# A four-layer graph network on one core: TensorE's block numbers loaded one turn ahead in two edge loops

## The chip, the cores and the metric

One NeuronCore of a Trainium2 chip runs the whole program in one launch. The metric is the device time of one execution in microseconds (us); several executions are timed and their median is compared. One further execution is profiled, and all rows below are of that one.

## What is computed

N = 3,125 nodes with 128 features and E = 50,000 edges sorted by their target go through four graph layers with a residual around each (a gated convolution in three passes, a relational attention, a typed attention with eight heads, and a message-passing layer). The change touches the last loop of the second and of the third layer. Both add up, for each target node, weighted rows of its edges:

```python
# relational attention, for each relation r
attn = e_exp / (e_sum[tgt] + 1e-10)
weighted = jnp.where(mask[:, None], Vn[src] * attn[:, None], 0.0)
h_prime = h_prime + jax.ops.segment_sum(weighted, tgt, num_segments=num_nodes)
# typed attention
ex = jnp.exp(scores - smax[dst])
den = jax.ops.segment_sum(ex, dst, num_segments=N)
w = ex / (den[dst] + 1e-10)
agg = jax.ops.segment_sum(V[src] * w[..., None], dst, num_segments=N)
```

## The kernel before

**Tiles and batches.** Edges are laid out in 416 tiles of 128 slots, so that all edges of a tile have their target in one block of 128 nodes (25 blocks). Four tiles are a batch (B = 4), which makes NB = 104 batches. Which block a tile belongs to is data: the table `nb` in SBUF holds the block numbers, and `blocks_of` (L289 to L295) loads the four of a batch into registers of one engine. Its cost on TensorE is, in the loops, one register operation for the address (recorded as FUSED_REGOPS of L291) and one TENSOR_LOAD of L291. The matmuls of the batch then take their address from these registers, each after a register operation of its own.

**Loops and slots.** `run` writes software pipelines: a list of (lag, body) for one engine, and in turn i the body with lag g works on batch i - g. Four turns make one pass of a hardware loop; the place of a turn in it, 0 to 3, is called a slot here. The first 12 turns and the last ones are written out. Each engine has its own `run` over the same batches, and they meet by semaphores that count batches.

**The last relational loop** ("att"; L2160 to L2186). In a turn, TensorE does `att_sums` for batch i - 8 (four fp32 matmuls of one-hot rows with value rows, L2180, adding into PSUM), two bf16 matmuls that only keep the engine busy (L2155), `att_lookups` for batch i - 3 (four small matmuls that fetch the softmax terms of the target nodes, L2167), and one more busy matmul. Its loop has 14 passes (turns 12 to 67); turns 68 to 111 are written out (`tail=STAY`) and are called the tail here. The last lookups are in turn 106. The lookups of two batches share a PSUM bank. VectorE (DVE) multiplies both at once (`mraw`), and only then may TensorE write the bank again; the even batch's lookup waits for that, which falls in slots 1 and 3:

```python
# DVE, pair_logits
dve.wait_ge(qa["node"], t.n + 1)
...
ch_w.step(tt(pick2[:, u]..., got, own, ALU.mult))
yield
ch_w.done()
dve.sem_inc(qa["picked"], 1)
# TensorE, att_lookups
pe.wait_ge(qa["onehotT"], t.n + 1)
if t.h == 0 and t.late(2):
    pe.wait_ge(qa["picked"], t.i)
blocks = blocks_of(pe, PE, t)
```

Before that product DVE makes `ohT` for a later batch (L1299), and it waits with it until TensorE has done the lookups of the turn.

**The second typed loop** ("trB"; L2304 to L2328). In a turn, TensorE does `tr_into` for batch i - 6 (eight fp32 matmuls, L2320 and L2321), five busy matmuls, `tr_lookups` for batch i - 3 (L2310), and four busy matmuls. `tr_into` waits for DVE's `messages` (L869, `msg<-ring,msg`), `tr_lookups` for `picked` of the batch before (DVE's reduction L1492). Its loop has 23 passes.

In both loops a turn has two calls of `blocks_of` on TensorE: one ahead of the sums and one ahead of the lookups.

Of the kernel before, what the change touches and what calls it, by code (L numbers as in the profile page):

```python
# [22 lines left out]
DVE, PE = mybir.EngineType.DVE, mybir.EngineType.PE  # L23
# [41 lines left out]
def build(nc, a, out):  # L65
    ctx = ExitStack()
    with ctx:
# [111 lines left out]
        class Join:  # L179

            def __init__(self, eng):
                self.eng, self.n = eng, 0
# [106 lines left out]
        def blocks_of(eng, which, t):  # L289

            _, values = nc.values_load_multi_w_load_instructions(  # L291
                nb[0:1, bass.ds(t.k * B, B)], engines=[which], min_val=0, max_val=NBLK - 1,
                skip_runtime_bounds_check_because="nb counts the blocks that end at or before a tile, cut at NBLK - 1")
            return values

        class Sems:

# [68 lines left out]
        def staying(k):  # L366

            o = (k - KEPT) * B * D if k < NB - DEEP else (k - NB + DEEP) * B * D
            return (aren if k < NB - DEEP else HA)[:, o:o + B * D].rearrange("p (j d) -> p j d", j=B)
# [492 lines left out]
        def _(dve):  # L862
# [141 lines left out]
            def accumulate(q, t, dst, src, op=ALU.add):  # L1004

                blocks = blocks_of(dve, DVE, t)
                for j in range(B):
                    if t.late(1) or j:
                        dve.wait_ge(q["acc"], t.n * B + j)
                    o = dst(blocks[j])  # L1010
                    tt(o, o, src(j), op).then_inc(q["acc"], 1)
                    yield
# [270 lines left out]
            for b0 in range(0, NBLK, 5):  # L1283
                _, at = nc.values_load_multi_w_load_instructions(
                    last[0:1, b0:b0 + 5], engines=[DVE], min_val=0, max_val=NT - 1,
                    skip_runtime_bounds_check_because="last counts tiles less one, and is cut at 0")
                for i in range(5):
                    ch(V.tensor_copy(MR[:, b0 + i, :], FD[:, :, bass.ds(at[i], 1)].rearrange("p c a -> p (c a)")))
# [619 lines left out]
        def _(pe):  # L1908
# [189 lines left out]
            def lookups(t):  # L2098
                pe.wait_ge(ql["onehotT"], t.n + 1)
                if t.late(2):  # L2100
                    pe.wait_ge(ql["picked"], t.n * B - B)
                    pe.wait_ge(ql["q_copied"], t.n - 1)
                blocks = blocks_of(pe, PE, t)
                for j in range(B):
                    by_src, by_dst = (oT[:, t.h, w, j * P:(j + 1) * P] for w in range(2))
                    for i in range(3):
                        M.matmul(ps[:, 5 + t.h, j * NCODE:(j + 1) * NCODE], by_src, KP[:, i, :], start=(i == 0), stop=(i == 2))
                    ins = M.matmul(ps[:, 4 + 3 * t.h, j * 3 * NREL:(j + 1) * 3 * NREL], by_dst,
                                   QP[:, bass.ds(blocks[j], 1), :, :].rearrange("p a i r -> p (a i r)"), start=True, stop=True)
                ins.then_inc(ql["node"], 1)  # L2110
# [42 lines left out]
            def keep_busy(n, w):  # L2153
                for _ in range(n):
                    M.matmul(ps[:, 6, 512 - w:512], iota_b[:, :], KP[:, :, :].rearrange("p i c -> p (i c)")[:, 0:w], start=False, stop=False)  # L2155

            def busy_after(n, w):
                return lambda t: keep_busy(n, w)

            def att_lookups(t):  # L2160
                pe.wait_ge(qa["onehotT"], t.n + 1)
                if t.h == 0 and t.late(2):
                    pe.wait_ge(qa["picked"], t.i)
                blocks = blocks_of(pe, PE, t)
                for j in range(B):
                    o = (t.h * B + j) * 6 * NREL
                    ins = M.matmul(ps[:, 7, o:o + 6 * NREL], oT[:, t.h, 0, j * P:(j + 1) * P],  # L2167
                                   MRP[:, bass.ds(blocks[j], 1), :, :, :].rearrange("p a c i r -> p (a c i r)"), start=True, stop=True)
                ins.then_inc(qa["node"], 1)

            def att_sums(t):
                pe.wait_ge(qa["onehot"], t.n + 1)
                stays = isinstance(t.k, int) and t.k >= KEPT
                if stays:
                    pe.wait_ge(qa.gath[t.s4], t.u * (16 * B) + 16 * B)
                else:
                    pe.wait_ge(rel_in[t.s4], t.u * 16 + 16)
                blocks = blocks_of(pe, PE, t)
                for j in range(B):
                    ins = M.matmul(psf[:, bass.ds(blocks[j] * D, D)], oh[:, t.s4, j, :],  # L2180
                                   staying(t.k)[:, j, :] if stays else ring[:, t.s4, j, 0:D], start=False, stop=False)
                ins.then_inc(qa["sums"], 1)
                keep_busy(2, 368)
            keep_busy(14, 368)
            run(pe, [(8, att_sums), (3, att_lookups), (8, busy_after(1, 368))], tail=STAY)
            for z in range(7):  # L2186
                ins = M.matmul(ps[:, z, :], zero_b, any_b, start=False, stop=True)
# [126 lines left out]
            def tr_into(t):  # L2314
                pe.wait_ge(qt["onehot"], t.n + 1)
                pe.wait_ge(qt["messages"], t.n + 1)
                pe.sem_inc(pe_go, 1)
                blocks = blocks_of(pe, PE, t)
                for j in range(B):
                    M.matmul(psf[:, bass.ds(blocks[j] * D, D)], oh[:, t.s4, j, :], msg[:, t.s4, j, 0:D], start=False, stop=False)  # L2320
                    ins = M.matmul(psf[:, bass.ds(blocks[j] * NHEAD + NPAD, NHEAD)], oh[:, t.s4, j, :], msg[:, t.s4, j, D:W2N],  # L2321
                                   start=False, stop=False)
                ins.then_inc(qt["sums"], 1)
                keep_busy(5, 176)
            keep_busy(14, 176)
            run(pe, [(6, tr_into), (3, tr_lookups), (6, busy_after(4, 176))])
            for z in range(7):
                ins = M.matmul(ps[:, z, :], zero_b, any_b, start=False, stop=True)  # L2328
# [130 lines left out]
```

## Time and profile before

| | us |
|---|---|
| median of 3 executions | 4722.01 (4713.43 to 4728.32) |
| the profiled execution, its own time | 4720.9 |
| its span | 4719.2 |
| relational loop with its tail, by TensorE's sums | 2771.2 to 3015.6 |
| typed loop, by TensorE's sums | 3683.8 to 4003.2 |

The three stretches of rows 2 are the relational loop, its tail, and the typed loop.

The profile names engines PE (TensorE's matmuls), PEld (its weight loads), DVE, ACT, POOL (GpSimd) and SP; a name with q behind it (PEldq) is the instruction sequencer of that engine, which reads the program in order, does register work itself and hands matmuls to the engine. "Idle before" is time in which an engine stood still ahead of an instruction, with what ended it; "issue" there means that the profile shows no semaphore as the cause.

### The profile page before, as it was taken

The page shows a single profiled execution, that of the slowest core. Times are in us where ns is not written, and L with a number is a line of the kernel's source. Part 1 is how long each engine was busy: PE and PEld are TensorE (multiplying, and loading weights), DVE is VectorE, ACT ScalarE, POOL GpSimd, SP SyncE. Part 2 cuts the span into 40 slices and gives each one's busy share as a digit, 9 for nine tenths or more (in the row PEclk, how much of TensorE's full clock was granted, in tenths as well). Part 3 has the DMA queues.
Part 4 walks back from the last instruction along what each step waited for, and adds up shares of the span by engine and source line. Part 5 has one row for each costly group of instructions (what it writes and reads, how often), then busy time and mean ns, then how long its engine had stood idle before and what let it go on. Part 6 is the DMA issues. An engine that isn't in the chain of part 4 may idle for free.

```text
span 4719.2 us, 84827 instructions
## 1 busy us (share of the span) xinstructions
PE 3031.3 (64%) x20660; PEld 2625.6 (56%) x20661; DVE 2728.5 (58%) x8099; ACT 719.9 (15%) x1742; POOL 2811.9 (60%) x2911
## 2 busy tenths in 40 slices
PE   0000088887677767777575547777777888667776
PEld 0000078886567656676453336556666788566665
DVE  5200078886444444444699966646666666655554
ACT  1000022222111111111121035510000000411111
POOL 2777767774777747777147777237777000077773
PEclk9999999997555565555698579875555899878887
DMA  6333355554322232222265256376667443033333
GB/s 227 77 94 78 77 152 160 158 160 83 102 78 80 79 62 80 78 79 79 36 186 140 86 170 174 57 211 185 186 186 171 124 128 106 15 92 92 91 92 52
DMA packets 620485, 538.16 MB, mean 114 GB/s; under 512 B 234870, under 2 KB 517075, under 8 KB 620243
## 3 DMA queue, kind: packets, MB, share of 16 engines
q0 software_dynamic: 99328, 211.51, 18.8%
q1 hardware_dynamic: 380306, 223.96, 16.4%
q10 hardware_dynamic: 140736, 101.37, 7.6%
q8 instruction: 47, 0.77, 0.1%
q14 instruction: 68, 0.55, 0.0%
HBM read 394.47 MB, written 142.07 MB: 114 GB/s over the span
## 4 chain that ended last, share of the span: by engine, by line
POOL 39%; issue 20%; PE 18%; DVE 9%; DMA 9%; SPq 1%; DVEq 1%; ACT 1%; PEldq 0%; POOLq 0%; ACTq 0%; PEld 0%
POOL ring L823 29%; POOL arena L853 6%; POOL slot_records L809 5%; PE ps L2320 3%; PE ps L2155 3%; DMA arena<-in_edge_attr 3%; PE ps L2180 2%; DMA ring<-table_gine,idx 1%; DMA arena<-table_keys_values,idx 1%; DVE arena L869 1%; DVE msg L1213 1%; DMA slot_values<-arena 1%; PE ps L2321 1%; DMA slot_records<-arena,slotr 1%; DVE oh L869 1%
## 5 line engine op out<-in xcount | busy, mean ns | idle before, releaser
L823 POOL DMA_INDIRECT ring<-table_gine,idx x1248 | 1177.8, 944 | 495.6 <-issue 373.6
L823 POOL DMA_INDIRECT ring<-table_msg,idx x416 | 395.7, 951 | 605.3 <-DMA table_msg<-arena 478.9
L869 DVE TENSOR_TENSOR mraw<-ps,ring 128x512 f32<-128x512 f32 x416 | 287.5, 691 | 703.2 <-DMA ring<-table_gine,idx 477.1
L2005 PE MATMUL ps<-oh,msg 128*128 128x128 f32 x1664 | 421.5, 433 | 274.5 <-DVE HA L869 191.1
L869 DVE TENSOR_TENSOR HA<-HA,ps 128x128 f32 (+1 forms) x1664 | 476.2, 286 | 181.2 <-DVE HA L869 146.1
L1972 PE MATMUL ps<-wt,ear 65*128 65x128 f32 x2496 | 514.3, 374 | 90.5 <-DVE mraw L869 73.7
L853 POOL DMA_INDIRECT arena<-table_keys_values,idx x416 | 395.9, 952 | 268.4 <-DVEq L189 141.9
L2005 PEld LDWEIGHTS ps<-oh,msg 128*128 128x128 f32 x1664 | 362.8, 321 | 332.9 <-DVE HA L869 304.0
L1972 PEld LDWEIGHTS ps<-wt,ear 65*128 65x128 f32 x2496 | 476.2, 283 | 110.5 <-DVE mraw L869 76.6
L809 POOL DMA_INDIRECT slot_records<-arena,slotr x400 | 385.7, 964 | 207.8 <-issue 120.7
L844 POOL DMA_INDIRECT HA<-table_rel,idx x320 | 356.3, 1113 | 234.7 <-DMA table_rel<-arena 137.5
L1659 ACT ACTIVATE msg<-mraw 128x512 f32<-128x512 f32 x416 | 261.9, 630 | 1483.6 <-DVE mraw L869 973.4
L1982 PE MATMUL ps<-ident,small 128*128 128x128 f32 x416 | 67.9, 287 | 559.1 <-DVEq L1037 559.1
L1982 PEld LDWEIGHTS ps<-ident,small 128*128 128x128 f32 x416 | 53.3, 162 | 559.5 <-issue 558.2
L1962 PE MATMUL ps<-msg,oh 128*128 128x128 f32 (+1 forms) x1664 | 265.5, 309 | 146.0 <-DVE HA L869 142.6
L1962 PEld LDWEIGHTS ps<-msg,oh 128*128 128x128 f32 x1664 | 226.6, 211 | 172.9 <-DVE HA L869 148.5
L944 DVE TENSOR_SCALAR slotr<-arena 125x8 int32 (+1 forms) x50 | 9.7, 195 | 470.6 <-DMA arena<-in_edge_attr 470.6
L2232 PEld LDWEIGHTS ps<-gm,oh 128*128 128x128 f32 x832 | 185.2, 328 | 108.3 <-issue 100.3
L2232 PE MATMUL ps<-gm,oh 128*128 128x9 f32 x832 | 194.6, 364 | 78.4 <-DVE oh L869 78.3
L2402 PE MATMUL ps<-arena,ear 128*128 128x128 f32 x832 | 225.1, 361 | 10.9 <-DVE ohT L1597 10.9
L869 DVE TENSOR_TENSOR oh<-iota_n,dl 128x512 f32<-128x512 f32 x312 | 215.4, 691 | 28.4 <-DVE small L869 25.9
L869 DVE TENSOR_TENSOR oh<-ps,dl 128x512 f32<-128x512 f32 x312 | 213.6, 685 | 0.3 <-issue 0.2
(394 smaller groups left out, 6247.4 us busy)
## 6 DMA issues: line engine op xcount, KB each, us to landing
ear<-edge_attr_T SPq DMA_DIRECT2D x312, 128.0 KB
ear<-slot_rows ACTq DMA_DIRECT2D x208, 128.0 KB
slot_values<-arena SPq DMA_DIRECT2D x104, 256.0 KB, 3.4
ring<-slot_values SPq DMA_DIRECT2D x104, 256.0 KB, 3.0
slot_records<-msg SPq DMA_DIRECT2D x32, 650.0 KB, 11.6
arena<-slot_records SPq DMA_DIRECT2D x104, 200.0 KB, 2.8
edge_attr_T<-arena ACTq DMA_DIRECT2D x104, 192.0 KB
ring<-table_gine,idx POOLq DMA_INDIRECT x1248
```

The costliest lines, as they stand in the source:

```text
L809: pool.indirect_dma_start(out=rec[:, :], out_offset=bass.IndirectOffsetOnAxis(ap=slotr[:, h, c:c + 1], axis=0), in_=recb[:, h, c, :], in_o ...
L823: pool.indirect_dma_start(out=ring[:, k % 4, j, 0:width], out_offset=None, in_=table[:, :], in_offset=bass.IndirectOffsetOnAxis(ap=idx[:, ...
L844: pool.indirect_dma_start(out=vdeep[:, k % DEEP, j, :] if k < KEPT else staying(k)[:, j, :], out_offset=None, in_=tab1[:, :], in_offset=ba ...
L853: pool.indirect_dma_start(out=kvring[:, k % 4, j, :], out_offset=None, in_=tab2[:, :], in_offset=bass.IndirectOffsetOnAxis(ap=idx5[:, k * ...
L869: return V.tensor_tensor(o, x, y, op)
L1659: A.activation(msg[:, t.s4, :, 0:D], mraw[:, t.h], ACT.Relu).then_inc(q["relu"], 1)
L1962: ins = M.matmul(out_of(t, j), oh[:, t.s4, j, :], x, start=True, stop=True)
L1972: ins = M.matmul(ps[:, 2 * t.h if t.of else 0, j * P:(j + 1) * P], ear[0:EA + 1, t.h, j * P:(j + 1) * P], wt[0:EA + 1, o:o + D], start=Tru ...
L2005: ins = M.matmul(ps[:, 4 + t.s4, j * P:(j + 1) * P], msg[:, t.s4, j, 0:D], oh[:, t.s4, j, :], start=True, stop=True)
L2155: M.matmul(ps[:, 6, 512 - w:512], iota_b[:, :], KP[:, :, :].rearrange("p i c -> p (i c)")[:, 0:w], start=False, stop=False)
L2232: ins = M.matmul(ps[:, 6 + t.h, 9 * j:9 * j + 9], oh[:, t.s4, j, :], gm[:, t.s4, j, 0:9], start=True, stop=True)
L2402: M.matmul(o, ear[:, t.h, j * P:(j + 1) * P], MW[:, 0:D], start=True, stop=False)
```

## The change

A small class holds the registers of the next batch. Behind the sums of a turn in slots 0, 1 and 2 it loads the numbers that the next turn's sums need; the sums of slots 1, 2 and 3 find them loaded. The sums of slot 0 load their own, as before. Lookups are unchanged. In the relational loop a batch's slot is (s + 8) mod 4, in the typed loop (s + 6) mod 4, which is what the numbers 8 and 6 are for.

```diff
+        class BlocksAhead:
+
+            def __init__(self, lag):
+                self.lag, self.held = lag, None
+
+            def of(self, t):
+                held = self.held if t.s + self.lag > 0 else None
+                self.held = None
+                return held or blocks_of(nc.tensor, PE, t)
+
+            def load_next(self, t):
+                ahead = Batch(t.r, t.s + 1, t.of)
+                if t.s + self.lag < 3 and ahead.real():
+                    self.held = blocks_of(nc.tensor, PE, ahead)
...
+            att_blocks, typed_blocks = BlocksAhead(8), BlocksAhead(6)
...
-                blocks = blocks_of(pe, PE, t)
+                blocks = att_blocks.of(t)
                 for j in range(B):
                     ins = M.matmul(psf[:, bass.ds(blocks[j] * D, D)], oh[:, t.s4, j, :],
                                    staying(t.k)[:, j, :] if stays else ring[:, t.s4, j, 0:D], start=False, stop=False)
                 ins.then_inc(qa["sums"], 1)
+                att_blocks.load_next(t)
                 keep_busy(2, 368)
...
-                blocks = blocks_of(pe, PE, t)
+                blocks = typed_blocks.of(t)
...
                 ins.then_inc(qt["sums"], 1)
+                typed_blocks.load_next(t)
                 keep_busy(5, 176)
```

In the program of before, slot 3 of the relational loop reads on TensorE as follows, from the lookups of slot 2 (their last matmul) to the lookups of slot 3. ISA is a register operation, the names in brackets are the semaphores that an instruction waits for, and L2155 is busy work.

```order
L2167 MATMUL ps<-MRP,ohT 128x30
L2155 MATMUL ps<-KP,iota_b 128x368
L2172 REGISTER_ALU
L291 ISA [waits rel_values_in3,att_onehot]
L291 TENSOR_LOAD nb
L2180 ISA
L2180 MATMUL ps<-ring,oh 128x128
...
L2155 MATMUL ps<-KP,iota_b 128x368 x2
L2161 REGISTER_ALU
L291 ISA [waits att_picked,att_onehotT]
L291 TENSOR_LOAD nb
L2167 ISA
```

In the changed program the same place reads so (L2170, L2184, L2189 and L2197 are L2155, L2167, L2172 and L2180 of before).

```order
L2184 MATMUL ps<-MRP,ohT 128x30
L2170 MATMUL ps<-KP,iota_b 128x368
L2189 REGISTER_ALU
L2197 ISA [waits rel_values_in3,att_onehot]
L2197 MATMUL ps<-ring,oh 128x128
...
L2170 MATMUL ps<-KP,iota_b 128x368 x2
L2178 REGISTER_ALU
L291 ISA [waits att_picked,att_onehotT]
L291 TENSOR_LOAD nb
L2184 ISA
```

Between the lookups of slot 2 and the wait for `att_picked` there is now no load. In slots 1 and 2 of the changed program a load stands there too, but behind the sums; this is slot 2:

```order
L2197 ISA [waits rel_values_in2,att_onehot]
L2197 MATMUL ps<-ring,oh 128x128
...
L291 ISA
L291 TENSOR_LOAD nb
L2170 MATMUL ps<-KP,iota_b 128x368 x2
L291 ISA [waits att_onehotT]
L291 TENSOR_LOAD nb
L2184 ISA
```

The numbers of all kinds of instructions on TensorE are the same in both programs (196 loads, 1,097 ISA, 121 register and 443 semaphore instructions as written); nothing changes on the other engines.

## Rows read from the trace of the kernel before

**Rows 1.** The page: span, and the chain that ended last by engine.

```profile
span 4719.2 us, 84827 instructions
...
POOL 39%; issue 20%; PE 18%; DVE 9%; DMA 9%; SPq 1%; DVEq 1%; ACT 1%; PEldq 0%; POOLq 0%; ACTq 0%; PEld 0%
```

**Rows 2.** Windows: length, busy us of PE, PEld, DVE, ACT, POOL; clock, DMA share, GB/s.

```profile
2771.20:2942.20 171.00, 130.76 (x1020) 101.34 (x1020) 109.18 (x273) 90.33 (x308) 131.34 (x131) 0.98 0.71 198
2942.20:3015.60 73.40, 65.10 (x518) 50.00 (x519) 54.84 (x137) 43.78 (x155) 35.58 (x35) 1.00 0.42 59
3683.80:4003.20 319.40, 287.66 (x2993) 267.50 (x2994) 205.94 (x511) 23.37 (x102) 0.00 (x0) 0.98 0.44 122
```

**Rows 3.** Waits of PE, 2790 to 3016 us: total us, times, longest.

```profile
PE ps L2180 <- issue: 39.0, 89, 0.9
```

**Rows 4.** PE's sequencer, 2873.0 to 2875.3: ns min/median/max, first and last start.

```profile
L291 PEldq FUSED_REGOPS  x2: 46/46/46, 2873.0 to 2874.2; - x2
L291 PEldq TENSOR_LOAD <-nb x2: 329/329/329, 2873.1 to 2874.3; - x2
L2180 PEldq FUSED_REGOPS  x4: 46/46/46, 2873.5 to 2873.9; - x4
L2163 PEldq EVENT_SEMAPHORE  x1: 51/51/51, 2874.1 to 2874.1; - x1
L2167 PEldq FUSED_REGOPS  x4: 46/46/46, 2874.7 to 2875.1; - x4
```

**Rows 5.** The same view, 2451.7 to 2453.5, in an earlier loop.

```profile
L291 PEldq TENSOR_LOAD <-nb x1: 329/329/329, 2451.8 to 2451.8; - x1
```

**Rows 6.** Timeline of PEld there: start, us, instruction, idle before.

```profile
2452.19 0.18 PEld L2107 LDWEIGHTS ps<-KP,ohT 128*128 128x128 bf16 x3 [0.90 <-issue]
```

**Rows 7.** Timeline, relational loop, from the lookups of slot 2 to slot 3's.

```profile
2872.68 0.29 PE L2167 MATMUL ps<-MRP,ohT 128*128 x4
...
2873.09 0.48 DVE L1299 TENSOR_SCALAR ohT<-ear,pcol 128x512 bf16<-128x512 uint8 x1 [1.22 <-PE ps L2167]
...
2873.57 0.40 DVE L869 TENSOR_TENSOR mraw<-ps,TY 128x240 f32<-128x240 f32 x1
...
2874.81 0.50 PEld L2167 LDWEIGHTS ps<-MRP,ohT 128*128 128x128 bf16 x4
```

**Rows 8.** Timelines of DVE and PEld: two in the loop, three in the tail.

```profile
2844.20 0.40 DVE L869 TENSOR_TENSOR mraw<-ps,TY 128x240 f32<-128x240 f32 x1
...
2853.97 0.40 DVE L869 TENSOR_TENSOR mraw<-ps,TY 128x240 f32<-128x240 f32 x1
...
2940.08 0.40 DVE L869 TENSOR_TENSOR mraw<-ps,TY 128x240 f32<-128x240 f32 x1
...
2944.40 0.40 DVE L869 TENSOR_TENSOR mraw<-ps,TY 128x240 f32<-128x240 f32 x1
...
2941.17 0.22 PEld L2167 LDWEIGHTS ps<-MRP,ohT 128*128 128x128 bf16 x2 [0.25 <-issue]
```

**Rows 9.** PE's sequencer in the typed loop, slot 3, 3861.20 to 3864.22.

```profile
L291 PEldq TENSOR_LOAD <-nb x2: 331/332/334, 3861.4 to 3863.2; - x2
...
L2317 PEldq EVENT_SEMAPHORE  x1: 51/51/51, 3861.2 to 3861.2; - x1
L2320 PEldq FUSED_REGOPS  x4: 51/51/51, 3861.8 to 3862.6; - x4
```

**Rows 10.** Timeline, typed loop: sums of slots 1, 2, 3, 0, and DVE's message product.

```profile
3856.10 0.48 PE L2320 MATMUL ps<-msg,oh 128*128 128x128 f32 x2 [0.34 <-issue]
...
3859.11 0.48 PE L2320 MATMUL ps<-msg,oh 128*128 128x128 f32 x2 [0.26 <-issue]
...
3861.89 0.48 PE L2320 MATMUL ps<-msg,oh 128*128 128x128 f32 x2
...
3863.15 0.69 DVE L869 TENSOR_TENSOR msg<-ring,msg 128x512 f32<-128x512 f32 x1
...
3865.36 0.48 PE L2320 MATMUL ps<-msg,oh 128*128 128x128 f32 x2 [0.72 <-issue]
```

## The prediction

> **What bounds the kernel now.** I read the page first: the span, and the chain that ended last [rows 1]. One fifth of that chain is "issue", time in which an engine stood still and no semaphore was the cause, and 18% is PE. Then a window over each stretch that the change touches [rows 2]: the relational loop lasts 171.0 us, its tail 73.4, the typed loop 319.4. PE is busy for 130.8, 65.1 and 287.7 us of them, POOL for 131.3 and 35.6 and not at all, DVE for less than PE everywhere. So no engine is full; TensorE comes nearest, and its clock is at the upper level for nearly all of this time (PEclk 0.98 to 1.00). What ends its idle time? In the relational loop with its tail, 39.0 us in 89 pieces ahead of the sums are "issue" [rows 3]. That idle time is what the change aims at: it looks like the price of loading block numbers.
>
> The rows of the sequencer tell more. In one turn of the relational loop [rows 4] it stands so: register operation for the address at 2873.0, load at 2873.1, the four register operations of the sums at 2873.5 to 2873.9, the wait for `picked` at 2874.1, address at 2874.2, load at 2874.3, the four of the lookups at 2874.7 to 2875.1. No hole is left: every instruction starts 0.1 us behind the one ahead, or 0.4 us behind it where that is a load (0.33 us by itself). Matmuls between them take no visible place. The typed loop reads the same [rows 9]: wait at 3861.2, load at 3861.4, the register operations of eight matmuls from 3861.8 on, and the next load at 3863.2. So in both loops the sequencer, not the array, sets the pace: a turn lasts as long as its list of instructions, and PE idles where the list is thin in matmuls.
>
> **Does a load hold up what doesn't need its value?** In these loops the instruction behind a load always needs it, so they can't tell. An earlier loop can. There the load starts at 2451.8 [rows 5], and the first weights behind it, L2107, have an address fixed in the program. PEld had been idle for 0.90 us, and they start at 2452.19 [rows 6]: 0.39 us behind the load's start. So the sequencer hands nothing on while it loads. The Trainium skill (Advanced Engine Details and Errata, Sequencer Loop) says that other engine instructions can be read and queued while a control instruction executes. By that rule the moved load would cost nothing, the sum would be that of the first rival below, and the row speaks against it.
>
> **The change part by part.** In each loop 78 loads (three of four turns) with their address operation, 0.5 us together (2873.0 to 2873.5 [rows 4]), go from ahead of the sums to behind the sums of the turn before. None is added and none is removed.
>
> *The sequencer's own list.* Same length, so nothing: 0 us. The bounds come from the rounding of the rows: a moved load could cost up to 0.04 us more or less with another instruction behind it (0.39 from load to weights in [rows 5, 6], 0.4 from load to register operation in [rows 4]), and 156 of them make 6 us either way. I take 0, since every load seen takes 0.33 us whatever stands beside it.
>
> *What is late next.* The sums of all slots stay where they are, but the lookups of slots 0, 1 and 2 now come 0.5 us later behind the sums of their turn, as the load stands between. The lookups of slot 3 don't, for slot 0 loads its own. So the way from the lookups of slot 2 to those of slot 3 is 0.5 us shorter for the sequencer. Is DVE's answer there in time? After the lookups of slot 2 (last at 2872.68 + 0.29) DVE, which had waited 1.22 us for them, makes `ohT`, then `mraw`, which ends at 2873.57 + 0.40 = 2873.97 [rows 7]; then it signals `picked`. The lookups of slot 3 load weights at 2874.81, 0.84 us later. How short can this way be? In the tail `mraw` ends at 2940.08 + 0.40 = 2940.48 and the weights start at 2941.17, 0.69 us later [rows 8]; there PE had been idle, and I read it as the wait that binds. The loop has one register operation of 0.1 more on this way, so it can't be shorter than 0.79, and 0.84 - 0.79 = 0.05 us is all the slack. Taking 0.5 us off leaves a stall of 0.5 - 0.05 = 0.45 us in slot 3 of each pass. DVE can't answer sooner, since it starts at the lookups. 14 passes: **6.3 us**. Bounds: 0 if the slack is really over 0.5, 14 * 0.5 = 7 if there is none.
>
> *The tail.* There the way from lookups to `picked` binds in each pair of turns: the products end 4.32 us apart (2940.08 to 2944.40), against 9.77 us for two pairs in the loop (2844.20 to 2853.97) [rows 8]. Behind the wait in slot 3 stand the lookups of slot 3, then load, sums, load and lookups of slot 0, which feed DVE's next product. The change puts one load more, that for slot 1, between the sums and lookups of slot 0. Its 0.4 us (no address operation where the code is written out) is then on the chain, once in four turns; what it takes away ahead of the wait of slot 3 only lengthens a stall. Slot 0 turns from 72 to 104 are nine: 9 * 0.4 = **3.6 us**. Bounds: 0, and 9 * 0.5 = 4.5.
>
> *Cover that goes.* Other waits keep their distance: the sums' waits in slots 1 to 3 come 0.5 us later than before, together with the lookups that feed DVE. POOL's gathers end well ahead of the tail's end (35.6 us busy in its 73.4 [rows 2]) and nothing is queued for them. In the typed loop `picked` is signalled early in the turn. The tightest is slot 0's wait for messages: the product ends at 3863.15 + 0.69 = 3863.84, the sums start at 3865.36 [rows 10], and from a sums' wait to the sums it takes 0.7 (3861.2 to 3861.89 [rows 9, 10]). That leaves 0.8 us; the lookups of slot 2 come 0.5 later, so 0.3 stays, and I price the typed loop at 0.
>
> **Sum.** 4720.9 (own time of the profiled execution; span 4719.2) + 0 + 6.3 + 3.6 = 4730.8. The median of the runs is 1.1 above that execution, so **4732 us**, 0.2% over before. A measurement of this kernel can tell about 0.3% (14 us) from no change, so this counts as within it.
>
> **The rivals.**
>
> *First: the load is hidden after all, faster.* If the sequencer went on past a load, the idle time ahead of the sums would go. In the typed loop that is 0.34 in slot 1, 0.26 in slot 2 and none in slot 3 [rows 10]: 0.6 * 26 = 16 us. In the relational loop the chain over `picked` allows two pairs in 2 * 4.32 = 8.64 us instead of 9.77: 1.1 * 14 = 16 us, and nothing in the tail. Together -32: 4690. For it: 39.0 us of "issue" idle [rows 3]. Against it: the weights that waited 0.39 us for a load that they don't use [rows 5, 6]. The rule named above (the Trainium skill, Advanced Engine Details and Errata, Sequencer Loop) is the one by which it would go this way. Chance 0.12.
>
> *Second: no difference.* The slack of slot 3 may be greater than the rows' 0.05, or the stall may be given back, since PE is idle for 40 of 171 us [rows 2]. Against: the sequencer has no hole in which to give it back [rows 4]. 4722, chance 0.26.
>
> *Third: the typed loop pays too, slower.* If DVE's messages come later than reckoned, slot 0's wait there stalls. It decides from a delay of 0.3 us over the 0.5 that I gave the lookups of slot 2; a stall of 0.5 us in each of 23 passes adds 11.5 to the 9.9, 4743. For it: DVE is busy for 205.9 of 319.4 us there [rows 2], 2.0 us in a turn of 3.1, and its steps wait for each other. Against it: 0.3 us of slack is left, and it is only one slot. Chance 0.14.
>
> My forecast has 0.45, and 0.03 is left for what I don't see (the clock falling in a stall, for one).
>
> **How the numbers follow.** The first rival ends below the 0.3%, nearly the whole third above it, of my own forecast some 0.04: faster 0.11, same 0.72, slower 0.17. For 8 in 10 the range has to hold my forecast, the second and the third: from 4706, which leaves out most of the first, to 4748, the third with most of the 6 us that bound the loads' own cost.
>
> **What would show it.** The sequencer's rows after: load, busy work and the next load in a row behind the sums, each load again followed 0.4 us later. Idle time of PE ahead of L2197 (sums) in slots 1 to 3 gone, and as much new idle time ahead of L2184 (lookups). In the loop, `mraw` of two pairs 10.2 us apart instead of 9.77, and 0.79 us from its end to slot 3's weights instead of 0.84; in the tail, pairs 4.3 and 4.7 us apart in turn. The typed loop 319.4 us long within 2. I am wrong if loads overlap the busy work (both loops then shorten), if the pace of the relational loop stays at 9.77, or if the typed loop lengthens by over 3 us.

## The result, and the profile after

The changed kernel takes 4735.84 us (median of 14 executions, 4726.17 to 4750.06) against 4722.72 us for the kernel before (14, 4713.43 to 4732.64): a ratio of 1.0025, 95% interval 1.0014 to 1.0036, that is 7 to 17 us more. The time was forecast at 4732 us and its cause in the relational loop held. One sign that I had named as proof of error did appear, though: in the profile the typed loop is 10 us longer.

The page's span, and then windows of the relational loop, its tail and the typed loop, as in [rows 2] (length, busy us of PE, PEld, DVE, ACT, POOL; clock, DMA share, GB/s):

```profile
span 4731.5 us, 84827 instructions
```

```profile
2766.00:2945.70 179.70, 151.35 (x1039) 106.76 (x1040) 110.33 (x277) 90.61 (x309) 137.34 (x140) 0.97 0.71 192
2945.70:3019.20 73.50, 67.01 (x501) 50.01 (x501) 53.27 (x134) 43.16 (x152) 26.79 (x26) 1.00 0.38 49
3686.20:4016.00 329.80, 312.55 (x2995) 289.65 (x2996) 205.58 (x511) 23.39 (x102) 0.00 (x0) 0.95 0.43 119
```

From the first sums to the last, the relational loop with its tail went from 244.4 to 253.2 us (the cut between loop and tail isn't at the same instruction; their sum is what compares), the typed loop from 319.4 to 329.8. The rest of the span gave back 7 us, but that can't be credited to the change: the stages ahead bring the first relational sums anywhere from 2766 to 2785 us in the profiles of this study.

**Relational loop, sequencer.** The rows that answer to [rows 4] and [rows 7]: PE's sequencer from 2871.0 to 2873.2 us, line by line (x times: ns min/median/max, first and last start). L2197 are the sums in the turn of slot 3, L2178 a register operation behind them, L2180 the wait for `picked`. The load and the four register operations of the lookups (L2184) follow it.

```profile
L2197 PEldq FUSED_REGOPS  x4: 46/46/46, 2871.0 to 2871.4; - x4
L2178 PEldq ALU_OP  x1: 32/32/32, 2871.5 to 2871.5; - x1
L2180 PEldq EVENT_SEMAPHORE  x1: 51/51/51, 2872.1 to 2872.1; - x1
```

The list that had no hole in [rows 4] has one now: from 2871.5 to 2872.1. Taken from the starts in the trace it is 0.55 us instead of 0.09, a stall of 0.46. (The numbers of these sums had been loaded a turn earlier, and no load for the next turn follows in slot 3.) The timeline beside it shows what the sequencer waits for:

```profile
2871.11 0.49 DVE L1314 TENSOR_SCALAR ohT<-ear,pcol 128x512 bf16<-128x512 uint8 x1 [1.23 <-PE ps L2184]
...
2871.59 0.40 DVE L884 TENSOR_TENSOR mraw<-ps,TY 128x240 f32<-128x240 f32 x1
...
2872.78 0.47 PEld L2184 LDWEIGHTS ps<-MRP,ohT 128*128 128x128 bf16 x4 [0.56 <-issue]
```

The product ends at 2871.99 and the lookups' weights start at 2872.78: 0.79 us, the shortest that the prediction held possible from [rows 8], where it had been 0.84. DVE's own steps did not get longer: the sequencer now arrives before its answer.

**Pace.** DVE's products in the loop, and in the tail (start, us):

```profile
2851.01 0.40 DVE L884 TENSOR_TENSOR mraw<-ps,TY 128x240 f32<-128x240 f32 x1
...
2861.30 0.40 DVE L884 TENSOR_TENSOR mraw<-ps,TY 128x240 f32<-128x240 f32 x1
...
2945.67 0.40 DVE L884 TENSOR_TENSOR mraw<-ps,TY 128x240 f32<-128x240 f32 x1
...
2949.92 0.39 DVE L884 TENSOR_TENSOR mraw<-ps,TY 128x240 f32<-128x240 f32 x1
...
2954.41 0.40 DVE L884 TENSOR_TENSOR mraw<-ps,TY 128x240 f32<-128x240 f32 x1
...
2963.35 0.40 DVE L884 TENSOR_TENSOR mraw<-ps,TY 128x240 f32<-128x240 f32 x1
```

Two pairs in the loop: 2861.30 - 2851.01 = 10.29 us instead of 9.77. In the tail the pairs are 4.25 and 4.49 us apart in turn. Four pairs take 17.68 (2945.67 to 2963.35); before, the four from the 2944.40 of [rows 8] took 17.10, ending here:

```profile
2961.50 0.40 DVE L869 TENSOR_TENSOR mraw<-ps,TY 128x240 f32<-128x240 f32 x1
```

Not every pass of the loop pays the half microsecond. From the first sums of batch 4 to those of batch 60, the 14 passes of the loop, it took 143.2 us before (2781.8 to 2925.0) and 149.4 after (2776.1 to 2925.5): 6.2 more and not 14 * 0.52 = 7.3. In the second profiles of the two kernels, below, it took 144.7 and 149.9: 5.2 more. One pass in each is long by a wait for the DMA into `ring` (4.2 us before, 4.1 after), and it took 15.0 us before and 13.5 after; so part of what the stalls ahead of it had cost may be made up there, which no run separates.

**Where the idle time went.** Waits of PE from 2784 to 3018 us, beside the 39.0 us of [rows 3]:

```profile
PE ps L2197 <- issue: 13.5, 21, 0.9
PE ps L2184 <- issue: 10.7, 50, 0.4
```

The idle time ahead of the sums fell from 39.0 to 13.5 us, and ahead of the lookups it rose from 0.9 to 10.7. That looks like 15 us won, in a loop that got 9 us longer. It isn't: PE's "busy" time rose as well, from 195.9 to 218.4 us over loop and tail [rows 2], with the same matmuls. Where the array had run through queued matmuls it now gets them one by one from the sequencer, and four lookups that took 0.29 us in [rows 7] take 0.56 (2872.79 to 2873.35). Each of the four is recorded with 0.18 to 0.19 us both times; they started 0.03 to 0.05 us apart and now start 0.12 apart, and all that their records cover counts as busy.

**Typed loop, pace.** The sums of slot 0, after and (last row) before:

```profile
3852.32 0.48 PE L2338 MATMUL ps<-msg,oh 128*128 128x128 f32 x2 [0.76 <-issue]
...
3864.73 0.48 PE L2338 MATMUL ps<-msg,oh 128*128 128x128 f32 x2 [0.76 <-issue]
```

```profile
3853.01 0.48 PE L2320 MATMUL ps<-msg,oh 128*128 128x128 f32 x2 [0.70 <-issue]
```

A pass takes 12.41 us instead of 12.35 (3853.01 to the 3865.36 of [rows 10]). Slots 1 to 3 have no idle time ahead of their sums any more, and nothing is won by it. That is 0.06 * 23 = 1.4 us for the loop. The starts in the trace tell its source: a load with the next address operation or a wait behind it holds the sequencer for 0.41 us, one with the matmuls' register operations right behind it for 0.39.

**Typed loop, start.** The other 9 us are in its first 34 us. Windows of 12 us from the first sums (the last-but-two figure is the granted clock), before and after:

```profile
3683.90:3695.90 12.00, 11.97 (x83) 11.98 (x84) 5.73 (x14) 0.69 (x3) 0.00 (x0) 0.58 0.37 98
```

```profile
3686.20:3698.20 12.00, 11.98 (x70) 11.98 (x71) 5.72 (x14) 0.69 (x3) 0.00 (x0) 0.50 0.37 98
3698.20:3710.20 12.00, 12.00 (x78) 12.00 (x79) 4.46 (x12) 0.46 (x2) 0.00 (x0) 0.50 0.32 94
3710.20:3722.20 12.00, 12.00 (x88) 12.00 (x88) 5.64 (x14) 0.69 (x3) 0.00 (x0) 0.59 0.25 73
```

PE is never idle there, and its clock is at the lower level (0.50, 1.2 GHz) for 34 us instead of some 10 (12 us at a mean of 0.58 are 10 us at 0.50 and 2 at 1.00; the expectations below say 8). Such a start is called cold here, and one at the upper level warm. Whether the change does this was a question for the experiments.

### The profile page after: what moved, and what is told of

Read it like the earlier page. It is cut to its first block, busy times and chain, and to the rows that moved or that the text cites. A ratio compares the mean times of both kernels' runs of the same rounds, so it can differ in the third digit from the quotient of the medians.

```text
span 4731.5 us, 84827 instructions
## 1 busy us (share of the span) xinstructions
PE 3079.3 (65%) x20660; PEld 2656.1 (56%) x20661; DVE 2726.0 (58%) x8099; ACT 719.0 (15%) x1742; POOL 2808.1 (59%) x2911
## 4 chain that ended last, share of the span: by engine, by line
POOL 38%; PE 19%; issue 19%; DVE 10%; DMA 10%; SPq 1%; DVEq 1%; ACT 1%; POOLq 0%; ACTq 0%
POOL ring L838 28%; POOL arena L868 5%; POOL slot_records L824 5%; PE ps L2338 3%; PE ps L2170 3%; DMA arena<-in_edge_attr 2%; PE ps L2197 2%; DMA ring<-table_gine,idx 2%; DMA arena<-table_keys_values,idx 2%; DVE arena L884 1%; DMA slot_values<-arena 1%; PE ps L2339 1%; DVE msg L1228 1%; PE ps L2184 1%; DVE oh L884 1%
## 5 line engine op out<-in xcount | busy, mean ns | idle before, releaser
L1977 PE MATMUL ps<-msg,oh 128*128 128x128 f32 (+1 forms) x1664 | 266.9, 310 | 147.9 <-DVE HA L884 144.7
L2170 PE MATMUL ps<-KP,iota_b 128*128 128x176 bf16 (+1 forms) x1276 | 195.0, 267 | 41.1 <-DVEq L1308 40.5
```

What stands on the lines that cost most here:

```text
L1977: ins = M.matmul(out_of(t, j), oh[:, t.s4, j, :], x, start=True, stop=True)
```

## The experiments

Ratios are to runs of the kernel before on the same chip, with 95% intervals.

### One loop at a time, and a control

Relational loop alone: from the changed kernel

```diff
                 ins.then_inc(qt["sums"], 1)
-                typed_blocks.load_next(t)
                 keep_busy(5, 176)
```

> The change in the relational loop alone; the typed loop is that of before. Theory (the sequencer hands nothing on while it loads, and slot 3 then waits for `picked`): the relational loop's passes of four turns go from 9.8 to 10.3 us, its turns written out behind the loop take a few us more, 253 us from the first sums to the last instead of 244; the typed loop keeps 12.34 us a pass. Time 4730 to 4733 against 4722.7 before. Rival (the loss lies in the typed loop, and the relational loop's stall is made up elsewhere): within 3 us of before. Second question: the typed loop's start at the lower clock (8 us long before, 34 us after). If that is chance from execution to execution it can be long here too; if it belongs to the typed loop's change it is short here.

Typed loop alone:

```diff
                 ins.then_inc(qa["sums"], 1)
-                att_blocks.load_next(t)
                 keep_busy(2, 368)
```

> The change in the typed loop alone; the relational loop is that of before. Theory: relational passes 9.8 us as before; typed passes 12.41 us instead of 12.34 (22 of them: 1.6 us more), so 4724 to 4725 if the start at the lower clock is chance. Rival (the typed change itself makes the loop start at the lower clock for 34 us instead of 8): 10 to 11 us more, 4733 to 4734, with the long cold start in the profile.

The control, the kernel before with no edit:

> The kernel before, without any edit, as a control. It should come out at 1.000 within 0.1%. Its second profile shows how far the stretch at the lower clock at the start of the typed loop (8 us in the first profile), the start of the relational loop (2771 us in the first) and the passes (9.8 and 12.34 us) vary by themselves. If the cold stretch is chance it may be anything up to the 34 us seen with the change; if not, it is 8 us again.

Measured: relational alone 1.0026 (1.0014 to 1.0038); typed alone 1.0005 (0.9993 to 1.0018); control 1.0004 (0.9993 to 1.0016). Windows of the relational loop with its tail (relational alone), of both loops (typed alone), and again of the relational loop (control):

```profile
2776.20:3029.60 253.40, 218.43 (x1538) 156.87 (x1539) 163.51 (x409) 134.09 (x462) 162.24 (x161) 0.98 0.62 148
```

```profile
2784.90:3031.50 246.60, 197.84 (x1538) 152.81 (x1539) 164.18 (x409) 133.88 (x462) 166.29 (x166) 0.97 0.64 155
3700.40:4019.80 319.40, 301.66 (x2995) 277.56 (x2995) 205.97 (x511) 23.40 (x102) 0.00 (x0) 0.99 0.43 122
```

```profile
2775.60:3022.70 247.10, 198.22 (x1538) 153.26 (x1539) 163.77 (x409) 134.12 (x462) 167.37 (x166) 0.97 0.64 155
```

The relational loop alone is as slow as the whole change; the typed change alone costs between -3 and +8 us by its interval. The typed loop, changed alone, is as long as before: its slower pace is there, and its clock rose a little earlier in this profile. So that loop's change doesn't bring the long cold start each time, as that and the slower pace in every run would be 11 us, 1.0024, above its interval. The relational window varies by 2.7 us between two profiles of the kernel before (244.4 and 247.1); 0.8 of it is PE's one long wait for the DMA into `ring` (4.2 and 5.0 us).

### Which of the three moved loads costs

Relational loop only: both kernels are the changed one without `typed_blocks.load_next`. First without the load ahead for slot 3, then with that one alone:

```diff
-                if t.s + self.lag < 3 and ahead.real():
+                if t.s + self.lag < 2 and ahead.real():
```

> Relational loop only, and there only two of the three moved loads: the sums of slots 1 and 2 get their numbers from the turn before, slot 3 loads its own again; typed loop of before. Theory (the loss in the loop is slot 3's wait for `picked`, for which the load ahead for slot 3 took away the cover): passes of the relational loop back at 9.8 us (at most 9.85), no stall ahead of L2180's wait; 14 passes give back 6 to 7 of the 9 us, so the loops's first to last sums take 246 us and the time is 2 to 4 us over before (ratio 1.0005 to 1.001). Rival (each load placed behind the sums costs by itself, in proportion to their number): passes 10.13, two thirds of the loss stays, ratio 1.0017.

```diff
-                if t.s + self.lag < 3 and ahead.real():
+                if t.s + self.lag == 2 and ahead.real():
```

> The reverse: relational loop only, and there only the load for slot 3 goes behind the sums of slot 2; slots 1 and 2 load their own. Theory: the whole stall comes with this one load, passes 10.25 to 10.3 us; in the turns behind the loop this load costs nothing, as a wait follows it. Ratio 1.0015 (7 us). Rival (in proportion to the loads moved): passes 9.95, ratio 1.0008.

Measured: without slot 3 1.0002 (0.9993 to 1.0012), slot 3 alone 1.0022 (1.0007 to 1.0037). Products of two pairs, in the loop, of the first and of the second:

```profile
2850.36 0.40 DVE L884 TENSOR_TENSOR mraw<-ps,TY 128x240 f32<-128x240 f32 x1
...
2860.22 0.40 DVE L884 TENSOR_TENSOR mraw<-ps,TY 128x240 f32<-128x240 f32 x1
```

```profile
2849.96 0.40 DVE L884 TENSOR_TENSOR mraw<-ps,TY 128x240 f32<-128x240 f32 x1
...
2860.19 0.40 DVE L884 TENSOR_TENSOR mraw<-ps,TY 128x240 f32<-128x240 f32 x1
```

9.86 and 10.23 us a pass: two of the moved loads cost 0.09 a pass, the third alone 0.46. The rival, a price in proportion to the loads, had 10.13 and 9.95, the other way round. In the loop the loss is one load's: the one that took the cover from the wait for `picked`.

One thing in the second expectation was wrong: that this load costs nothing in the tail. There four pairs took 17.10 us before and 17.68 with all three loads moved. With the load for slot 3 alone they take 17.92:

```profile
2945.02 0.40 DVE L884 TENSOR_TENSOR mraw<-ps,TY 128x240 f32<-128x240 f32 x1
...
2962.94 0.40 DVE L884 TENSOR_TENSOR mraw<-ps,TY 128x240 f32<-128x240 f32 x1
```

With the other two moved they take 17.19 (2945.90 to 2963.09), in pairs 4.07 and 4.52 us apart in turn. The order of the instructions explains it. Between the wait in slot 1 and the lookups of slot 2, slot 2 then has its own load and the one for slot 3: one more than before. With the loads for slots 1 and 2 moved, one load comes in between the wait in slot 3 and the lookups of slot 0, and one goes between slot 1 and slot 2: the two nearly cancel. So in the tail the number of loads between a wait and the next pair's lookups decides, whichever load it is.

### The way over DVE made shorter

In the changed kernel DVE multiplies before it makes the next one-hots, and TensorE waits for the product's own count:

```diff
                 V.tensor_scalar(oT[:, t.h, 0], drow8[:, t.s4], iota_p, None, ALU.is_equal).then_inc(qa["onehotT"], 1)
+                yield
...
                 ch_w.done()
-                dve.sem_inc(qa["picked"], 1)
...
-                    pe.wait_ge(qa["picked"], t.i)
+                    pe.wait_ge(qa["chain"], t.i * 3 - 2)
```

> The changed kernel, and in the relational loop DVE multiplies the lookups of slot 2 before it makes the next `ohT` (0.40 us less between the lookups and the product's end), and TensorE waits for the product itself instead of the signal that DVE gives behind it (about 0.1 us less). Theory (the stall of 0.45 us is the way lookups, `ohT`, `mraw`, signal): that way is 0.5 us shorter, so the stall of slot 3 falls to 0.0 to 0.05 us and passes go from 10.3 to 9.8 us, 14 of them 6.5 us; behind the loop the same way binds in each pair of turns (4.3 us), so passes there go from 8.9 to 8.1 (where the sequencer's own list is the floor), some 5 us. Ratio to before 1.000 (0.999 to 1.001), against 1.0025 for the change alone. Rival (the sequencer, not the way over DVE, became longer with the change): passes stay at 10.3, ratio 1.0025.

Measured: 4719.84 us, 0.9988 (0.9979 to 0.9997), faster than both kernels. DVE now multiplies at once and makes `ohT` behind it, and the products two passes apart in the loop, then two pairs apart in the tail:

```profile
2851.86 0.41 DVE L884 TENSOR_TENSOR mraw<-ps,TY 128x240 f32<-128x240 f32 x1 [1.17 <-PE ps L2184]
...
2871.54 0.41 DVE L884 TENSOR_TENSOR mraw<-ps,TY 128x240 f32<-128x240 f32 x1 [1.19 <-PE ps L2184]
2871.86 0.48 DVE L1314 TENSOR_SCALAR ohT<-ear,pcol 128x512 bf16<-128x512 uint8 x1
...
2949.77 0.41 DVE L884 TENSOR_TENSOR mraw<-ps,TY 128x240 f32<-128x240 f32 x1 [0.70 <-PE ps L2184]
...
2958.08 0.41 DVE L884 TENSOR_TENSOR mraw<-ps,TY 128x240 f32<-128x240 f32 x1 [0.78 <-PE ps L2184]
```

9.84 us a pass (two take 2871.54 - 2851.86 = 19.68): the stall is gone, what stays is the sequencer's list. In the tail two pairs take 8.31 us instead of 8.74 (2945.67 to 2954.41 above). The stretch from the first relational sums to the last is 237.6 us, against 253.2 with the change alone and 244.4 before.

The same edit on the kernel before:

> The kernel before with the shorter way over DVE alone (DVE multiplies before it makes the next `ohT`, TensorE waits for the product's own count); loads as before. Theory: in the relational loop the sequencer's list binds, so passes stay at 9.77 to 9.83 us; in the tail, where the way over DVE binds, four turns take 8.2 to 8.3 us instead of 8.6, ten times 0.35: 3 to 5 us less in all, ratio 0.999. So the changed kernel with this edit (0.9988) owes nothing to the moved loads. Rival (the moved loads help once the wait is gone): this kernel is slower than that one by some 5 us or more, ratio 1.000 or above.

Measured: 0.9981 (0.9969 to 0.9993). Products in the loop, then in the tail:

```profile
2858.32 0.41 DVE L869 TENSOR_TENSOR mraw<-ps,TY 128x240 f32<-128x240 f32 x1 [1.17 <-PE ps L2167]
...
2868.11 0.41 DVE L869 TENSOR_TENSOR mraw<-ps,TY 128x240 f32<-128x240 f32 x1 [1.21 <-PE ps L2167]
...
2939.63 0.41 DVE L869 TENSOR_TENSOR mraw<-ps,TY 128x240 f32<-128x240 f32 x1 [0.61 <-PE ps L2167]
...
2947.60 0.41 DVE L869 TENSOR_TENSOR mraw<-ps,TY 128x240 f32<-128x240 f32 x1 [0.60 <-PE ps L2167]
```

9.79 us a pass in the loop, as before, and 7.97 in the tail, even a little under the 8.31 with the moved loads. The moved loads win nothing where the wait no longer binds either (0.9988 with them, 0.9981 without); the gain is the edit's own, and by the profile all of it is in the tail. The tail had been forecast at 8.2 to 8.3.

### Fewer loads

The kernel before, with one load of 8 registers for two turns, in slots 0 and 2 of both loops, for sums and lookups:

```diff
+            def of(self, t):
+                if (t.s + self.lag) % 2 and self.held is not None:
+                    held, self.held = self.held, None
+                    return held
...
+                _, values = nc.values_load_multi_w_load_instructions(
+                    nb[0:1, bass.ds(t.k * B, 2 * B)], engines=[PE], min_val=0, max_val=NBLK - 1,
...
+                self.held = values[B:]
+                return values[:B]
...
-                blocks = blocks_of(pe, PE, t)
+                blocks = att_look.of(t)
```

> The kernel before, but in both loops the block numbers of two turns are read by one load of 8 registers (in slots 0 and 2, for lookups and for sums), so each pass of four turns has 4 loads instead of 8. Theory (the sequencer's list sets the pace): each load with its address operation costs 0.5 us, so if a load of 8 costs what one of 4 does, typed passes go from 12.34 to about 10.4 us, 22 of them 43 us; relational passes from 9.8 to about 8.9, where the way over `picked` binds, 12 us: 4722.7 - 55 = 4668. If a load's time grows with its registers (8 take twice 0.33), only the address operations are saved, 0.4 a pass: 4722.7 - 9 - 6 = 4708. Rival (the pace is set by the matmuls, the busy work among them, and loads lie beside them): passes within 0.1 us of before, 4720 to 4725.

Measured: 0.9998 (0.9981 to 1.0014). Both sums of the theory, 4668 and 4708, missed. The time is the one that the rival had named, 4720 to 4725, but not for its reason, as the typed passes did get shorter. Sequencer and sums in one pass of the typed loop, and two products 9.85 us apart in the relational loop:

```profile
L308 PEldq TENSOR_LOAD <-nb x4: 589/590/593, 3812.2 to 3822.3; - x4
...
L2338 PEldq EVENT_SEMAPHORE  x4: 51/51/553, 3813.4 to 3821.5; - x4
```

```profile
3811.05 0.48 PE L2341 MATMUL ps<-msg,oh 128*128 128x128 f32 x2 [0.52 <-issue]
...
3823.05 0.48 PE L2341 MATMUL ps<-msg,oh 128*128 128x128 f32 x2 [0.52 <-issue]
```

```profile
2853.40 0.39 DVE L887 TENSOR_TENSOR mraw<-ps,TY 128x240 f32<-128x240 f32 x1
...
2863.25 0.40 DVE L887 TENSOR_TENSOR mraw<-ps,TY 128x240 f32<-128x240 f32 x1
```

A load of 8 takes 0.59 us where one of 4 takes 0.33: its time is mostly a price per register, some 0.065 us by these two (an estimate: 0.26 for four more). The typed pass takes 12.00 us (3811.05 to 3823.05), 0.35 less than before; one of the four waits for messages (L2338) now lasts 0.55, and eats half of what the sequencer saved. The relational pass gained nothing; that `picked` binds it, the next run shows. In the profile, the 10 us won in the typed loop (309.5 from first to last sums) are lost in the relational loop and its tail, 254.3 us against 244.4 and 247.1. Four pairs of the tail take 18.17 us there instead of 17.10; the longer load on the way from a wait to the next pair's lookups would do that, but no run separates it.

The same with the shorter way over DVE of the section above:

> The kernel before with one load of 8 registers for two turns in both loops (as in the run with two turns' numbers in one load) and the shorter way over DVE in the relational loop (as in the run beside it). In the run without the shorter way, relational passes were 9.87 us although the sequencer's own list was 0.95 us a pass shorter (a load of 8 stands 0.65 us, two of 4 stand 0.78, and two address operations go), and slots waited 0.45 us for `picked`. Theory: with the wait gone, relational passes fall to 8.9 us (14 of them: 12 us less than before), behind the loop to about 8.1 from 8.6 (5 us); typed passes stay at 12.0 (22 of them: 7.5 us). Together 4722.7 - 25, ratio 0.995. Rival (another wait, for DVE's one-hots or the gathers, takes its place at once): relational passes 9.4 or more, ratio 0.998.

Measured: 4698.45 us, 0.9949 (0.9934 to 0.9965), the fastest so far. The relational pass:

```profile
2851.22 0.41 DVE L887 TENSOR_TENSOR mraw<-ps,TY 128x240 f32<-128x240 f32 x1 [0.71 <-PE ps L2188]
...
2860.10 0.41 DVE L887 TENSOR_TENSOR mraw<-ps,TY 128x240 f32<-128x240 f32 x1 [0.78 <-PE ps L2188]
```

8.88 us against the forecast's 8.9. With the wait gone, 0.9 us a pass taken off the sequencer's list is 0.9 us off the loop. The same edit with the wait in place was worth nothing. It also clears POOL, which in this loop is as busy as PE in [rows 2] (131.3 us of 171): its gathers are the same here, and didn't hold the pass at 9.8.

### The cold start of the typed loop

The changed kernel once more, with no edit:

> The changed kernel once more, without an edit: a second profile and a second ratio. In its first profile the typed loop began with 34 us at the lower clock (its first two passes took 18.97 and 16.96 us), and so it did in the changed kernel with the shorter way over DVE; in the kernel before (twice) and in five other variants the first pass took 13 to 15 us. If the long stretch goes with the changed kernel, it is here again; if it is a draw of each execution, it may be short, and then the loop takes 320 to 321 us. Ratio 1.0025, within 0.001.

Then with the idle gaps ahead of the typed loop's first sums filled, once in the changed kernel and once in the fastest one (two turns' numbers in one load, with the shorter way over DVE):

```diff
                 ins.then_inc(qt["node"], 1)
+                if isinstance(t.k, int) and t.k < 3:
+                    keep_busy(7, 176)
```

> The changed kernel, and behind each of the first three lookups of the typed loop, where PE sits idle for 1.0 us waiting for DVE, seven more matmuls of busy work (176 columns). Theory (the clock falls back to its lower level in these three idle gaps, and the first passes, in which PE is never idle, then run at 1.2 GHz): with the gaps filled the clock is at the upper level within the first pass, the first two passes take 12.5 to 15 us instead of 18.97 and 16.96, and the typed loop 320 to 322 us instead of 330. Rival (the clock's rise depends on what ran before the gaps): the first pass is 15 to 19 us whatever fills them. The time then depends on how often the long stretch comes in runs without the filling: ratio to before 1.000 to 1.0025.

> The kernel with one load for two turns' numbers and the shorter way over DVE (0.9949 of before, first typed pass 18.97 us), and the same filling of the three idle gaps. Theory: first typed pass 12 to 13 us, typed loop 309 us instead of 315, ratio 0.994 or a little below. Rival as in the run beside it: first pass unchanged, ratio 0.995.

Measured: 1.0033 (1.0020 to 1.0046), 1.0024 (1.0012 to 1.0036) and 0.9943 (0.9930 to 0.9955). Windows of 12 us from the first typed sums on: the first two of the changed kernel, and the first one of each of the other two, in that order:

```profile
3686.50:3698.50 12.00, 11.97 (x70) 11.98 (x71) 5.73 (x14) 0.69 (x3) 0.00 (x0) 0.50 0.33 98
3698.50:3710.50 12.00, 12.00 (x98) 12.00 (x99) 5.97 (x15) 0.69 (x3) 0.00 (x0) 0.68 0.36 93
```

```profile
3695.00:3707.00 12.00, 11.92 (x125) 11.51 (x126) 8.50 (x22) 1.15 (x5) 0.00 (x0) 1.00 0.49 139
```

```profile
3668.70:3680.70 12.00, 12.00 (x74) 12.00 (x75) 5.58 (x13) 0.65 (x3) 0.00 (x0) 0.54 0.40 103
```

The changed kernel was cold for some 20 us this time instead of 34. The filling gave a warm start once and a cold one once, and its ratios differ from those without it by less than the intervals. So my theory, that the three gaps of 1.0 us drop the clock, isn't shown. In the changed kernel's first profile it fits: ahead of the first sums, from 3679.0 to 3686.2, the mean granted clock is 0.74 with PE busy for 3.96 of these 7.2 us, so the clock had risen, and it is 0.50 behind them. But in the last of these runs it had risen too (0.68 over the 7.2 us ahead, PE busy for 5.74) and fell back with the gaps filled.

Does the change bring the long stretch? The kernel before with the shorter way over DVE answers that: it has no moved load and the typed loop of before, and its first two windows there are

```profile
3683.80:3695.80 12.00, 11.96 (x70) 11.97 (x71) 5.73 (x14) 0.69 (x3) 0.00 (x0) 0.50 0.33 98
3695.80:3707.80 12.00, 12.00 (x92) 12.00 (x93) 5.56 (x14) 0.69 (x3) 0.00 (x0) 0.64 0.32 94
```

So a long cold start comes without the change, and here without a rise ahead of it (0.50 over the 7.2 us before). Of the fourteen profiles here, the first typed pass takes 13 to 15 us in seven, 18 to 19 in six, and 11 in one. What decides it stays open. How often the long start came in the timed runs isn't known either, as each median has one profile; it is no large part of the change's loss, for the typed change alone measured 1.0005 and the relational change alone 1.0026.

## Why the prediction was right, and where it wasn't

- **"The sequencer, not the array, sets the pace"**: right, and shown in both directions. Idle time ahead of the sums fell from 39.0 to 13.5 us with no gain; taking 0.9 us off the list, once nothing else bound, took 0.9 us off the pass.
- **"The sequencer hands nothing on while it loads", against the first rival**: right. No loop got shorter by the move. The distance in [rows 5, 6] is 0.35 us by the unrounded start of the load (2451.84), not 0.39, which still holds the whole load of 0.33. The Trainium skill (Advanced Engine Details and Errata, Sequencer Loop) says that other engine instructions can be read and queued while a control instruction executes. Taken as the prediction took it, that would have given 4690 us; the trace, with these 0.35 us, and the measured 4736 don't agree with it for this load.
- **The stall of slot 3, 0.45 us, 6.3 us in all**: right in place, cause and size. 0.46 us measured, 0.79 us from product to weights as forecast. The runs with and without that one load show the place, and the shorter way over DVE removes it. Only "6.3 in all" is a little high: the 14 passes took 5.2 to 6.2 us more, the list's own share (below) included, since not all of them pay.
- **The sequencer's own list, 0**: too low by a little. Moved loads hold the sequencer 0.02 us longer each: 0.06 a pass in both loops, 14 * 0.06 + 23 * 0.06 = 2.2 us, of which 1.4 in the typed loop. The bound of 6 held it.
- **The tail, 9 * 0.4 = 3.6**: mis-sized. Pairs alternate as forecast, but 4.25 and 4.49 us apart, not 4.3 and 4.7; four turns take 0.29 us more (17.68 - 17.10 = 0.58 for eight), so 9 * 0.29 = 2.6. The mechanism held: one load more between a wait and the next lookups, once in four turns. Its price was too high because the lookups of slot 0 had been held by queued busy work a little longer than by the sequencer (before, their first register operation stands at 2951.6 and their matmuls start at 2952.14; after, 2953.2 and 2953.33); I charged the load in full, as if nothing lay beside it.
- **"As much new idle time ahead of the lookups"**: wrong as a sign. 25.5 us went (39.0 to 13.5), 9.8 came (0.9 to 10.7); the rest hides in what the profile calls busy.
- **The typed loop "319.4 within 2", and "wrong if it lengthens by over 3"**: the profile shows 329.8, so by my own words this sign fired. The third rival is not the cause: messages were in time, as idle time ahead of slot 0's sums is 0.76 us where it was 0.72 [rows 10]. 9 us are the lower clock in the first passes, which came without the change too. I had read the granted clock of the loop as one mean (0.98) and not its first 12 us at 0.58, where a longer stretch was to be feared.
- **The sum**: 9.9 us forecast, 13.1 measured (7 to 17). By the first two profiles it is 8.8 for the relational loop with its tail and 1.4 for the typed loop's pace, 10.2 together. The largest term and its cause were right; that the sum fits so closely is partly luck, as the stall and the tail were priced 2 to 3 us too high together and the sequencer's list 2.2 too low.

## What to carry to other kernels

Where matmuls take their addresses from registers, count the sequencer's list before looking at PE's idle time: moving a load doesn't shorten that list, it only moves the idle time. When you do move an instruction past a wait, ask which wait it had been covering; here one load of three cost nearly everything in the loop. Where such a wait binds already, as in the tail, count the instructions from it to what feeds the next answer. Shorten the chain behind that wait first, then fewer instructions pay in full: fewer loads alone were worth nothing here, the shorter chain alone 0.2%, both together 0.5%.

## What the runs showed of the hardware

- A load of 4 registers takes 0.33 us by itself and holds TensorE's sequencer for 0.39 to 0.41; one of 8 takes 0.59 and holds it for 0.65. Two turns' numbers in one load so save 0.13 us and the second address operation.
- PE's busy time rose by 22.5 us over the relational loop and its tail with the same matmuls, as they came singly; busy time didn't measure work here.
- The first typed passes took 11 to 19 us, by where in them the clock rose from 1.2 to 2.4 GHz; the changed typed loop took 319.4 us in one profile and 329.8 in another, almost all of it by that.
